# First attention: turned row maxima as two contraction rows of the shifted scores

## The edit

The negated turned maxima (two parts for each of two heads of a partition half) are no longer added by a matmul of their own. `k_stack` gets two more rows of ones for each head, set once, and `q_stack` two more rows that receive `shift` by two DMAs a group from GpSimd's queue, so that one matmul with 50 contraction rows does what two did with 48 and 64. The first scores and their maxima run six rounds ahead instead of four, and maxima are turned one group earlier. `k_parts` and `q_parts` have two buffers, so ScalarE no longer waits for the stacking of the sample before. ScalarE's two stacking DMAs of the first sample move to GpSimd, `mask` and `pick` fall away, and the order before the first round changes.

```diff
-        k_parts = sb("a_k_parts", [P, 2, DC * T], F32R)
-        q_parts = sb("a_q_parts", [P, 2, DC * T], F32R)
+        k_parts = sb("a_k_parts", [P, 2, 2, DC * T], F32R)
+        q_parts = sb("a_q_parts", [P, 2, 2, DC * T], F32R)
...
-        mask = sb("a_mask", [P, 2])
-        pick = sb("a_pick", [P, 2, P], F32R)
+        unit = sb("a_unit", [2, T])
...
-        def place(eng, parts, stack, which, half, par):
+        def place(eng, parts, stack, which, half, par, done):
 
             for i, part in which:
                 for e in range(HP):
                     eng.dma_start(stack[64 * e + DK * i:64 * e + DK * i + DK, par, 4 * half:4 * half + 4, :].bitcast(F32),
-                                  parts[64 * e:64 * e + 64, part, half * T:(half + 1) * T].bitcast(F32)).then_inc(s[("stack0", "stack1")[half]], DMA)
-
+                                  parts[64 * e:64 * e + 64, par, part, half * T:(half + 1) * T].bitcast(F32)).then_inc(done, DMA)
+
+        AHEAD = 6
...
+            pool.memset(unit[:, :], 1.0).then_inc(s["unit"], 1)
+            pool.wait_ge(s["unit"], 1)
+            for e in range(HP):
+                pool.dma_start(k_stack[64 * e + 3 * DK:64 * e + 3 * DK + 2, :, :, :].rearrange("p a r t -> p (a r) t").bitcast(F32),
+                               unit[:, None, :].broadcast_to([2, 2 * NR, T])).then_inc(s["units"], DMA)
...
+            def shift_in(G, g, par):
+
+                pause(pool, s["shift"], G + 1, s["pool_passed"])
+                for e in range(HP):
+                    pool.dma_start(q_stack[64 * e + 3 * DK:64 * e + 3 * DK + 2, par, 2 * g:2 * g + 2, :].bitcast(F32),
+                                   shift[64 * e:64 * e + 4, g % 2, :].bitcast(F32)).then_inc(s[("shifted0", "shifted1")[g % 2]], DMA)
+
             rstd_of(0)
-            pool.wait_ge(s["ident"], 1)
-            nc.gpsimd.tensor_tensor(mask[:, :], ident[:, 0:2], ident[:, 2:4], ALU.add).then_inc(s["mask"], 1)
-            pool.wait_ge(s["mask"], 1)
-            nc.gpsimd.tensor_tensor(mask[:, :], mask[:, :], ident[:, 64:66], ALU.add).then_inc(s["mask"], 1)
-            pool.wait_ge(s["mask"], 2)
-            nc.gpsimd.tensor_tensor(mask[:, :], mask[:, :], ident[:, 66:68], ALU.add).then_inc(s["mask"], 1)
-            pool.wait_ge(s["mask"], 3)
-            nc.gpsimd.tensor_copy(pick[:, :, :], mask[:, :, None].broadcast_to([P, 2, P])).then_inc(s["pick"], 1)
             rstd_of(1)
             pool.wait_ge(s["zeros"], 1)
+            pool.wait_ge(s["q_lo"], 1)
+            place(pool, q_parts, q_stack, Q_ROWS[2:], 0, 0, s["first_q"])
             pool.wait_ge(s["k_lo"], 1)
-            for i, part in K_ROWS:
-                for e in range(HP):
-                    pool.dma_start(k_stack[64 * e + DK * i:64 * e + DK * i + DK, 0, 4:8, :].bitcast(F32),
-                                   k_parts[64 * e:64 * e + 64, part, T:2 * T].bitcast(F32)).then_inc(s["first"], DMA)
+            place(pool, k_parts, k_stack, K_ROWS, 1, 0, s["first_k"])
             split_max(0, 0)
+            shift_in(0, 0, 0)
             split_max(1, 1)
+            shift_in(1, 1, 0)
+            split_max(2, 0)
 
             def batch(b, par, done, prep, more, old):
                 if prep:
                     rstd_of(b + 2)
-                for g in range(4 if more else 2):
-                    split_max(4 * b + 2 + g, g % 2)
+                shift_in(4 * b + 2, 2, par)
+                for g in range(3, 7 if more else 4):
+                    split_max(4 * b + g, g % 2)
+                    if g < 6:
+                        shift_in(4 * b + g, g % 4, par if g < 4 else 1 - par)
...
-                wait(act, s["stack0"], HALF * n)
-                wait(act, s["stack1"], HALF * n - HALF // 2)
-                if isinstance(n, int) and n == 1:
-                    act.wait_ge(s["first"], HALF // 2)
+                wait(act, s["stack0"], HALF * (n - 1) - 2 * DMA)
+                wait(act, s["stack1"], HALF * (n - 1) - HALF // 2)
+                if isinstance(n, int) and n == 2:
+                    act.wait_ge(s["first_k"], 6 * DMA)
+                    act.wait_ge(s["first_q"], 2 * DMA)
...
-            def shift_out(G, buf):
+            def shift_out(b, g):
+                G, buf = 4 * b + g, g % 2
                 act.wait_ge(s["turned"], G + 1)
-                wait(act, s["ST"], 2 * G - 2)
+                wait(act, s[("shifted0", "shifted1")[buf]], 2 * DMA * (2 * b + g // 2))
...
-                    if r % 2 and (more or r < 7):
-                        shift_out(G + 1, (r // 2 + 1) % 2)
+                        group_out(b, par, r // 2 - 1, more or r < 5)
+                    if r % 2 and (more or r < 5):
+                        shift_out(b, r // 2 + 2)
...
-            q_high(0, pV)
-            act.wait_ge(s["q_lo"], 1)
-            place(act, q_parts, q_stack, Q_ROWS[2:], 0, 0)
+            q_high(0, 0, pV)
             xnT_hi(1, flat(pT[:, 1, :, :]))
+            k_high(1, 1, pP)
+            q_high(1, 1, pK)
             act.wait_ge(s["load_g"], 2 * DMA)
             nc.scalar.activation(gates[:, :], gates[:, :], ACT.Tanh).then_inc(s["gate"], 1)
-            k_high(1, pP)
-            q_high(1, pK)
             shift_out(0, 0)
+            shift_out(0, 1)
...
-                    if r < 4:
-                        pair_max(NR * b + r + 4, 4 * b + r // 2 + 2, r)
-                    elif more:
-                        pair_max(NR * b + r + 4, 4 * b + r // 2 + 2, r)
+                    if more or r + AHEAD < NR:
+                        pair_max(NR * b + r + AHEAD, 4 * b + (r + AHEAD) // 2, (r + AHEAD) % NR)
...
-            k_low(1, pP)
+            k_low(1, 1, pP)
+            q_low(1, 1, pK)
             pair_max(0, 0, 0)
             pair_max(1, 0, 1)
-            q_low(1, pK)
             pair_max(2, 1, 2)
             pair_max(3, 1, 3)
+            pair_max(4, 2, 4)
+            pair_max(5, 2, 5)
...
-                n, G = NR * b + r, 4 * b + r // 2
+                n = NR * b + r
                 wait(pe, s["exp"], 2 * n)
                 if r % 2 == 0:
-                    pe.wait_ge(s["shift"], G + 1)
+                    pe.wait_ge(s[("shifted0", "shifted1")[r // 2 % 2]], 2 * DMA * (2 * b + r // 4 + 1))
                 for t in range(TT):
                     for e in range(HP):
-                        rows = slice(64 * e, 64 * e + 3 * DK)
-                        nc.tensor.matmul(pT[:, e, t, :], k_stack[rows, par, r, t * P:(t + 1) * P], q_stack[rows, par, r, :], start=True, stop=False)
-                    for e in range(HP):
-                        rows = slice(64 * e, 64 * e + 64)
-                        last = nc.tensor.matmul(pT[:, e, t, :], pick[rows, r % 2, :], shift[rows, r // 2 % 2, :], start=False, stop=True)
+                        rows = slice(64 * e, 64 * e + 3 * DK + 2)
+                        last = nc.tensor.matmul(pT[:, e, t, :], k_stack[rows, par, r, t * P:(t + 1) * P], q_stack[rows, par, r, :], start=True, stop=True)
...
-                    if r < 4:
-                        scores(b, par, r + 4)
+                    if r + AHEAD < NR:
+                        scores(b, par, r + AHEAD)
                     elif more:
-                        scores(b + 1, 1 - par, r - 4)
+                        scores(b + 1, 1 - par, r + AHEAD - NR)
...
-                    if r % 2 == 0 and (more or r < 6):
-                        turn_max(4 * b + r // 2 + 1, (r // 2 + 1) % 2)
+                    if r % 2 == 0 and (more or r < 4):
+                        turn_max(4 * b + r // 2 + 2, r // 2 % 2)
...
+            project_q(1, pK, (s["k_lo"], 1))
             scores(0, 0, 0)
-            project_q(1, pK, (s["k_lo"], 1))
             scores(0, 0, 1)
             scores(0, 0, 2)
-            pe.wait_ge(s["pick"], 1)
             pe.wait_ge(s["vb"], 1)
+            turn_max(0, 0)
             scores(0, 0, 3)
-            turn_max(0, 0)
+            scores(0, 0, 4)
+            turn_max(1, 1)
+            scores(0, 0, 5)
+            pe.wait_ge(s["units"], HP * DMA)
```

More of the change, by code:

```diff
@@ L153, in attention0 @@
         pV = pb("a_pV", [P, 512])
-        names = """bias x0 x1 x2 x ident ident0 first gate load_k load_q load_v load_b load_g load_o ctx next wk wq wv scale
-                   const ones zeros mask pick stats moments var rstd xn cT cT_hi cT_lo xT xT_hi xT_lo k k_hi k_lo q q_hi
-                   q_lo stack0 stack1 v vb S max parts turned shift ST exp PV oT oQ rsum on onT onT_sb wo ob res
+        names = """bias x0 x1 x2 x ident ident0 first_k first_q gate load_k load_q load_v load_b load_g load_o ctx next wk wq wv scale
+                   const ones zeros unit units stats moments var rstd xn cT cT_hi cT_lo xT xT_hi xT_lo k k_hi k_lo q q_hi
+                   q_lo stack0 stack1 v vb S max parts turned shift shifted0 shifted1 ST exp PV oT oQ rsum on onT onT_sb wo ob res
                    dve_passed pool_passed sp_passed""".split()
@@ L197, in stacks @@
                     if later(n):
```

(58 more changed lines are left out.)

## What the kernel has to compute

```python
x = x + tanh(g_xattn[0]) * L0_xattn(layernorm(x), ctx, ctx)      # the stage that changes
x = x + tanh(g_ffn[0])   * L0_ffn(layernorm(x))
x = x + tanh(g_xattn[1]) * L1_xattn(ctx, layernorm(x))
x = x + tanh(g_ffn[1])   * L1_ffn(x)

def L0_xattn(Q, K, V):                # 8 samples, 256 tokens, width 256, 16 heads of 16
    q, k, v = heads(Q @ Wq + bq), heads(K @ Wk + bk), heads(V @ Wv + bv)
    attn = softmax(q @ k.T / sqrt(16))
    return merge(attn @ v) @ Wo + bo
```

## Where the time went without the edit

| | before |
|---|---|
| median of 3 runs | 954.78 us |
| the profiled execution's own time | 955.44 us |
| its span | 953.6 us |
| TensorE (PE) busy | 846.5 us, 89% |
| VectorE (DVE) busy | 704.8 us, 74% |
| ScalarE (ACT) busy | 505.9 us, 53% |
| GpSimd (POOL) busy | 98.9 us, 10% |

### Profiler output for the unedited kernel

How to read it: one execution, slowest core, us unless ns; L and a number is a source line. 1 busy time by engine, 2 the same in 40 slices (tenths; PEclk the granted TensorE clock), 3 DMA queues, 4 the chain that set the end, 5 groups by cost and what they waited for, 6 DMA issues and landing times. The chain is left out here.

```text
span 953.6 us, 16759 instructions
## 1 busy us (share of the span) xinstructions
PE 846.5 (89%) x5559; PEld 677.7 (71%) x5559; DVE 704.8 (74%) x1588; ACT 505.9 (53%) x1068; POOL 98.9 (10%) x166
## 2 busy tenths in 40 slices
PE   4799999986577389999999999999899999998767
PEld 4677777654345268888888878888788888886323
DVE  4578878735665658888788778797688787875586
ACT  3366666642343146556556546556455555554764
POOL 3010010000400000010000000000000000000456
PEclk9599999996768799999999999999999999999887
DMA  7332222405000410000000000000000000000002
GB/s 145 110 110 91 98 97 68 150 1 189 0 1 0 101 53 12 1 1 12 1 12 1 1 14 1 1 12 1 3 12 1 1 1 2 1 1 1 1 1 89
DMA packets 37857, 33.33 MB, mean 35 GB/s; under 512 B 10225, under 2 KB 36529, under 8 KB 37521
## 3 DMA queue, kind: packets, MB, share of 16 engines
q1 hardware_dynamic: 37424, 31.76, 11.0%
q0 software_dynamic: 192, 0.39, 0.3%
q10 hardware_dynamic: 160, 0.13, 0.1%
HBM read 17.59 MB, written 2.10 MB: 21 GB/s over the span
## 5 line engine op out<-in xcount | busy, mean ns | idle before, releaser
L1410 ACT ACTIVATE c_probs<-c_pS,c_neg_max 128x512 f32<-128x512 f32 x128 | 88.2, 689 | 113.9 <-DVE c_neg_max L1554 113.9
L1554 DVE TENSOR_REDUCE c_neg_max<-c_pS 128x1 f32<-128x512 f32 x128 | 88.3, 690 | 66.7 <-PE c_pS L1811 64.8
L494 DVE TENSOR_REDUCE a_neg_max<-a_pS 128x2 f32<-128x512 f32 x128 | 82.4, 686 | 17.2 <-PE a_pS L645 16.7
L1549 DVE TENSOR_TENSOR c_pT_lo<-c_pT,c_pT_hi 128x512 fp32r<-128x512 f32 x128 | 87.1, 681 | 3.2 <-ACT c_pT_hi L1418 3.2
L356 ACT ACTIVATE a_probsT<-a_pT 128x512 f32<-128x512 f32 x128 | 69.6, 597 | 33.9 <-PE a_pT L661 33.0
L1828 PE MATMUL c_pO<-c_pT_hi,c_v_hi 128*128 128x256 f32 x256 | 77.5, 303 | 3.1 <-DVE c_pT_lo L1549 3.1
L1818 PE MATMUL c_pT<-ident,c_probs 128*128 128x128 f32 x512 | 77.4, 274 | 0.3 <-DVE c_probs L1561 0.3
L1818 PEld LDWEIGHTS c_pT<-ident,c_probs 128*128 128x128 f32 x512 | 64.3, 142 | 18.3 <-DVE c_probs L1561 0.8
L1418 ACT CAST c_pT_hi<-c_pT 128x512 fp32r<-128x512 f32 x128 | 74.0, 579 | 0.0
L1828 PE MATMUL c_pO<-c_pT_hi,c_v_lo 128*128 128x256 f32 x256 | 72.0, 281 | 0.0
L1828 PE MATMUL c_pO<-c_pT_lo,c_v_hi 128*128 128x256 f32 x256 | 72.0, 281 | 0.0
(11 more groups left out here) (372 smaller groups left out, 2177.0 us busy)
## 6 DMA issues: line engine op xcount, KB each, us to landing
a_q_stack<-a_q_parts SPq DMA_DIRECT2D x94, 64.0 KB, 2.6
a_k_stack<-a_k_parts SPq DMA_DIRECT2D x90, 64.0 KB, 2.6
a_ctx_in<-in_ctx_dram SPq DMA_DIRECT2D x8, 256.0 KB, 2.7
x_sb<-in_x_dram SPq DMA_DIRECT2D x8, 256.0 KB, 3.1
b_raw<-in_L_xattn_Wkv_dram SPq DMA_DIRECT2D x1, 2048.0 KB, 11.2
ctx_in<-in_ctx_dram SPq DMA_DIRECT2D x8, 256.0 KB, 2.7
out_dram<-x_sb SPq DMA_DIRECT2D x8, 256.0 KB, 2.2
b_raw<-in_L_xattn_Wq_dram SPq DMA_DIRECT2D x1, 1024.0 KB, 6.8
```

Source lines behind the costliest of these rows:

```text
L494: nc.vector.tensor_reduce(neg_max[:, r // 2 % 2, :, e, r % 2], pS[:, e, :, :], AX_X, ALU.max, negate=True).then_inc(s["max"], 1)
L1410: nc.scalar.activation(probs[:, u % 2, :], pS[:, u % 2, :], ACT.Exp, bias=neg_max[:, u % 4:u % 4 + 1], accum_out=sums[:, u % 4:u % 4 + 1]) ...
L1549: nc.vector.tensor_tensor(pT_lo[:, u // 2 % 2, :, half], pT[:, u % 2, :].rearrange("p (t q) -> p t q", q=P), pT_hi[:, u // 2 % 2, :, half] ...
L1554: nc.vector.tensor_reduce(neg_max[:, u % 4:u % 4 + 1], pS[:, u % 2, :], AX_X, ALU.max, negate=True).then_inc(s["max"], 1)
```

## Expected

TensorE was taken to set the pace in the first attention's steady part, with VectorE close behind. Keeping 11.5 us of 14.7 saved, less about 1 us at the start, gave about -10.5: 944.3 us, between 938 and 952 in eight of ten cases.

## Timing with the edit

About level: a run takes 0.42% less time than it did.

| | before | after |
|---|---|---|
| median of 20 runs each | 954.54 us | 951.24 us |
| lowest and highest | 953.05, 957.53 | 944.32, 955.72 |
| the profiled execution's own time | 955.44 us | 946.9 us |
| its span | 953.6 us | 945.1 us |
| PE busy | 846.5 us | 829.2 us |

The change makes the kernel 3.3 us shorter, ratio 0.9958, 95% interval 0.9944 to 0.9973.

What follows compares the result with a forecast made beforehand.

Steps and rivals of the forecast that it cites:

- What TensorE is spared: In each round two of the four pairs of matmuls go: 0.23 us a round, 14.7 us over 64 rounds.
- I keep 11.5 us of the 14.7.: In the first attention, 11.5 us of TensorE's 14.7 us saving stays, as VectorE and TensorE catch on each other's waits.
- Six rounds of lead soften that.: In the attention's rounds, six rounds of lead soften VectorE and TensorE catching on each other's waits; no size given.
- The landing should hide.: The turned maxima's DMA on GpSimd's queue hides: copied over 7 us before use; 64 KB landed in 3.7 us.
- The start costs about 1 us.: Before the first round: first maxima some 3 us earlier, but two more first-score rounds of about 2.2 us; costs about 1 us.
- The last rounds.: In the last rounds, where TensorE waits for the exponential, shorter shifted scores shorten the loop as well; no separate size.
- GpSimd's issuing comes late and TensorE waits in each group: Two DMA issues delay splitting the next maxima: 0.8 us in 32 groups, 26 us, giving 966 us; slower by over 0.2%: 0.10.

Runs made afterwards that it cites:

- a second set: The changed kernel once more, no edit, against the kernel before: 949.5 us, median of 9, against 955.32 us; ratio 0.9952.

## Review

### Why the prediction was right in its direction and wrong in its size

The forecast was 944.3 us, 10.5 us saved; the median is 951.24 us, 3.3 us saved over 20 runs (5.8 us in a second set, 9 runs against 18). The main cause is VectorE's maximum: TensorE may not write the next first scores until VectorE has taken the maximum of the ones before. From the third batch to the last round TensorE was spared 10.8 us (47 rounds at 0.23 us), and about 4 us of that shortened the time. Of the rest 5.2 us went in the four middle batches, to waits for the maximum, and 1.8 us in the seventh batch, most of it to a late landing. With each maximum taken over half the keys in both kernels, the change saved 10.7 us.

- *What TensorE is spared.* The forecast took two of four pairs of matmuls out of a round, 0.23 us. That held: the shifted scores take 0.23 us where they took 0.46, and rounds that nothing else limits are 0.25 us shorter.
- *"I keep 11.5 us of the 14.7."* This is the step that failed. It rested on VectorE's mean, 2.25 us of work in a round of 2.72 us, and allowed 3.2 us for waits of the two engines on each other. But the mean hides how late the maximum comes in single rounds. In the kernel before TensorE waited 0.21 us for it in round 1 of a middle batch, and in rounds 5 and 7 it was done only 0.05 and 0.14 us before TensorE needed its tile. A shorter matmul then mostly makes TensorE wait longer: rounds 0 and 1 take 5.96 us together in both kernels, and the waits for a maximum grew from 1.4 to 6.8 us between 60 and 200 us. A middle batch got shorter by 0.55 us of the 1.84 that TensorE was spared. That the maximum is the cause in the middle batches was shown by halving the keys that it reads, in both kernels: the change then saves 1.67 us in a batch, and 10.7 us in the kernel (950.92 to 940.2 us).
- *"Six rounds of lead soften that."* The lead didn't: with it in place the waits grew. The first scores have one PSUM tile, so by the kernel's own order scores n + 1 wait for maximum n, however early they are made; no run changed the lead alone. The Trainium skill says in Perfetto Trace Analysis, section Matmuls, that independent groups of matmuls should rotate through PSUM banks, so that one group's evacuation overlaps the next group's matmuls; the trace agrees so far that with one tile there is 0.71 us of waiting in one round, and no run gave the first scores a second tile.
- *The landing should hide.* It does in the middle batches, but not in two places. Ahead of the first round TensorE waited 0.42 to 1.16 us for the shift in the traces of the changed kernel. Ahead of the eighth batch it waited 1.3 to 1.8 us, where SyncE's loads of the next stage's weights are in flight. The seventh batch's last round took 4.0 to 4.5 us there, 2.84 us in the kernel before, and 2.59 us in the changed kernel with the loads left out; so the seventh batch gained nothing (18.78 us before, 18.77 after, 17.23 without the loads). The Trainium skill says in DMA: Bandwidth & Descriptors, section Issuing engines are not separate DMA queues, that DMAs of all issuing engines run on the same 16 engines and interleave; that agrees with the landing of up to 5.9 us beside the loads and at most 2.6 us in the same stretch without.
- *The start costs about 1 us.* It cost nothing up to the first shifted scores: they begin at 34.5 to 35.5 us in the traces, at 35.5 and 35.6 before. VectorE's first maximum began at 23.0 to 24.2 us instead of 27.8 to 28.2, up to 5 us earlier and not 3. What follows varies from execution to execution: the third batch began at 76.0, 77.5 and 80.8 us with 13.6, 17.2 and 21.6 us at half clock between 20 and 60 us, and in two traces of the kernel before at 80.8 and 80.5 us with 20.4 and 15.2 us. From there on the saving is 3.6 to 4.1 us in every trace; in the profiled execution 2.2 us in the four middle batches, none in the seventh, 1.7 in the eighth.
- *The last rounds.* The forecast let them keep the saving, and they did: 1.7 us over the seven rounds that begin with the eighth batch.
- *GpSimd's issuing comes late and TensorE waits in each group* was named as the way to the other side. It didn't happen: two issues take 1.12 us, and TensorE waited for the split maxima 1.2 us in all between 60 and 200 us.

So the gain that every trace shows is about 4 us, and the medians' 3.3 and 5.8 us lie around it. The profiled execution's span is 8.5 us shorter: 4.8 us of that was there when the third batch began. It had 6.8 us less at half clock up to then, which, at half the speed, accounts for at most 3.4 us (an estimate from these clocks); the rest of the 4.8 us is not explained.

Some things stay open. Cut off behind the attention, the two kernels took 226.22 and 223.07 us, medians of four, but the changed kernel ran at lower mean clocks (0.901 to 0.935 against 0.929 to 0.943), and its times follow them: 226.66 us at the lowest, 218.86 at the highest. Whether the changed start makes a long stretch at half clock likelier isn't shown: over the whole kernel the mean clock of 29 executions was 0.9366, and of 31 executions of the kernel before 0.9384, which is not clear of their spread. The later stages add to the spread: the next stage alone, from its first statistics to those of the stage after it, took 104.1 us in the trace before, and 107.4 and 102.5 in two traces after, from the same code. And the change has several parts (the contraction rows, the lead, the second buffers, the new order of the start); no run had one of them alone.

### What to carry to other kernels

A mean busy share of 83% doesn't say that an engine has slack. Look, round by round, at how long before it is needed the other engine's result is ready: here it came 0.2 us late in one round, and 0.05 and 0.14 us early in two others, and a saving ahead of so small a margin turns into wait. A lead that makes a tile earlier doesn't remove the wait on that tile's one buffer; and a DMA whose landing hides in the steady part must be looked at once more at the start and where large loads are issued.

### What the runs showed of the hardware

- Matmuls with 50 contraction rows cost TensorE what those with 48 and 64 did: in the kernel before, pairs with 48 and with 64 rows begin 0.10 to 0.12 us apart (152.96 to 153.42 us), and two pairs with 50 rows take 0.23 us.
- A DMA of 4 KB from GpSimd's queue takes 0.56 us to issue and lands in 2.4 us at the median, but up to 5.9 us beside loads of weights.
- The granted clock fell for a short time once more after the start: it was 0.76 from 55 to 62 us in the cut kernel before and 0.70 from 57 to 62 us in the cut kernel after, with TensorE busy for 6.28 of 7 and 4.11 of 5 us. The rounds there took 4.49 and 4.89 us, where the traces of the whole kernels, at full clock, have 3.04 and 3.34 us. Just before it fell, from 56 to 58 us, TensorE was busy for 1.36 and 1.15 of 2 us; in the whole kernel before it was busy for 1.32 of 2 us there, and the clock stayed at 1.00. Why it fell in one and not in the other isn't shown.
